# Selective scan: DRAM layout of the step sizes, and the number of transfers that replicate them and the C rows

### What is the reference?

```python
delta = softplus(delta @ W_dt.T + b_dt)             # step sizes, 256 channels
A = -exp(A_log)                                     # 256 channels x 16 states
deltaA = exp(delta[..., None] * A)
BX = delta[..., None] * Bm[:, :, None, :] * xc[..., None]
_, hs = associative_scan(combine, (deltaA, BX), axis=1)   # over 256 steps
y = einsum('bldn,bln->bld', hs, Cm) + Dp * xc
out = y * silu(z) @ W_out.T
```

### What was edited?

`d_dram` gets the shape [2, half, channel modulo eight, 16, step]. The store of the step sizes is made in two transfers, one for each half, that put the channel modulo eight outermost. A half is then replicated into `rep` by one transfer, in which each partition's source is a contiguous 16 KB, in place of eight. The C rows are replicated by one transfer in place of eight. The counts that the semaphore waits compare with follow.

```diff
--- before.py
+++ after.py
@@ -1167,7 +1167,7 @@
         ps_u = ps("ps_us", [P, TPB, DI])
         ps_a = ps("ps_as", [P, CH, L])
         ps_b = ps("ps_bs", [P, CH, L])
-        d_dram = nc.dram_tensor("d_dram", [2, DI, L], FP32).ap()
+        d_dram = nc.dram_tensor("d_dram", [2, CH, C8, MB, L], FP32).ap()
         c_dram = nc.dram_tensor("c_dram", [2, DS, L], FP32).ap()
 
         names = ("s_weights_in", "s_ident_ok", "w_ready", "a_exp_ok", "u_ps", "ut_ok", "s_xt_ps", "s_xt_ok", "b_ps", "b_ok", "conv_ps", "xc_ok",
@@ -1180,7 +1180,6 @@
          yv_ok, gated_ok, out_ps, chain_s, var_ok, pool_s, rstd_ok, x3_ok) = (sem(n) for n in names)
         rep_in = [sem(f"rep_in{h}") for h in range(CH)]
         WEIGHTS = 8
-        FULL = 16 * C8
 
         split = lambda g: (g // UNITS, g % UNITS // KS, g % KS)
 
@@ -1199,30 +1198,29 @@
 
                 def save_c(q):
                     sp.wait_ge(dbc_ok, q + 1)
-                    after(sp, c_in, FULL * (q - 1))
+                    after(sp, c_in, 16 * (q - 1))
                     sp.dma_start(c_dram[q % 2], dbc[DB:DA]).then_inc(c_saved, 16)
 
                 def spread_c(q):
 
                     sp.wait_ge(c_saved, 16 * (q + 1))
-                    after(sp, c_in, FULL * q)
+                    after(sp, c_in, 16 * q)
                     after(sp, prod_ok, UNITS * (q - 2))
-                    for c in range(C8):
-                        sp.dma_start(c_rep[c::C8, q % 3], c_dram[q % 2]).then_inc(c_in, 16)
+                    sp.dma_start(c_rep[:, q % 3], c_dram[q % 2].unsqueeze(1).to_broadcast([DS, C8, L])).then_inc(c_in, 16)
 
                 def save_delta(q):
                     sp.wait_ge(delta_ok, q + 1)
                     after(sp, decay_ok, UNITS * (q - 1))
-                    sp.dma_start(d_dram[q % 2].rearrange("(h p) t -> p h t", p=P), delta[:]).then_inc(d_saved, 16)
+                    for h in range(CH):
+                        sp.dma_start(d_dram[q % 2, h].rearrange("c m t -> m c t"), delta[:, h]).then_inc(d_saved, 16)
 
                 def spread_delta(q, h):
 
                     if h == 0:
-                        sp.wait_ge(d_saved, 16 * (q + 1))
+                        sp.wait_ge(d_saved, 16 * CH * (q + 1))
                     after(sp, decay_ok, UNITS * (q - 1) + KS * (h + 1) if q else 0)
-                    rows = d_dram[q % 2].rearrange("(h m c) t -> h c m t", m=MB, c=C8)
-                    for c in range(C8):
-                        sp.dma_start(rep[c::C8, h], rows[h, c].unsqueeze(0).to_broadcast([DS, MB, L])).then_inc(rep_in[h], 16)
+                    sp.dma_start(rep[:, h].rearrange("p m t -> p (m t)"),
+                                 d_dram[q % 2, h].rearrange("c m t -> c (m t)").unsqueeze(0).to_broadcast([DS, C8, MB * L])).then_inc(rep_in[h], 16)
 
                 for s in range(FIRST, ALL):
                     if (q := due(s, -8)) is not None:
@@ -1249,7 +1247,7 @@
                     q, n = g // UNITS, g % UNITS
                     pool.wait_ge(scan_ok, g + 1)
                     if n == 0:
-                        pool.wait_ge(c_in, FULL * (q + 1))
+                        pool.wait_ge(c_in, 16 * (q + 1))
                     nc.gpsimd.tensor_tensor(hs[:, g % HB], hs[:, g % HB], c_rep[:, q % 3].unsqueeze(1).to_broadcast([P, CT, L]),
                                             ALU.mult).then_inc(prod_ok, 1)
 
@@ -1384,7 +1382,7 @@
 
                 def decays(g):
                     q, h, ks = split(g)
-                    act.wait_ge(rep_in[h], FULL * (q + 1))
+                    act.wait_ge(rep_in[h], 16 * (q + 1))
                     after(act, scan_ok, g - 3)
                     for j in range(CT):
                         at = h * (CBLK // CH) + 4 * j + ks
@@ -1437,7 +1435,7 @@
 
                 def deltas(q):
                     dve.wait_ge(soft_ok, q + 1)
-                    after(dve, d_saved, 16 * q)
+                    after(dve, d_saved, 16 * CH * q)
                     after(dve, u_ok, q)
                     nc.vector.scalar_tensor_tensor(delta[:].rearrange("p h t -> p (h t)"), ps_b[:].rearrange("p h t -> p (h t)"), 0.0, ex[:],
                                                    ALU.max, ALU.add).then_inc(delta_ok, 1)
```

### What does the profiler show before the change?

How to read it: one execution, slowest core, us unless ns; L and a number is a source line. 1 busy time by engine, 2 the same in 40 slices (tenths; PEclk the granted TensorE clock), 3 DMA queues, 4 the chain that set the end, 5 groups by cost and what they waited for, 6 DMA issues and landing times. The chain is left out here.

```text
span 2584.1 us, 62714 instructions
## 1 busy us (share of the span) xinstructions
PE 2184.7 (85%) x22913; PEld 1490.0 (58%) x22913; DVE 2050.3 (79%) x4720; ACT 1842.6 (71%) x5097; POOL 1587.7 (61%) x1218
## 2 busy tenths in 40 slices
PE   6999999999999999899657888788788877457675
PEld 4666666666666666599635555555555555235554
DVE  4777777777778777667679898889889888789995
ACT  4777777787777777656558998999899898323232
POOL 3344444444444455334668889788888888747775
PEclk9999999999999999999879899899999989767788
DMA  3010111111100111223277888878888888300000
GB/s 91 19 23 20 23 23 23 23 23 23 23 19 14 23 26 24 84 79 95 83 140 153 161 168 166 167 153 167 168 160 165 170 168 156 62 0 17 13 17 21
DMA packets 291699, 203.45 MB, mean 79 GB/s; under 512 B 88865, under 2 KB 286018, under 8 KB 291394
## 3 DMA queue, kind: packets, MB, share of 16 engines
q1 hardware_dynamic: 287298, 191.06, 36.0%
q0 software_dynamic: 4096, 8.40, 1.1%
HBM read 167.38 MB, written 31.98 MB: 77 GB/s over the span
## 5 line engine op out<-in xcount | busy, mean ns | idle before, releaser
L1253 POOL TENSOR_TENSOR hs<-hs,c_rep 128x1024 f32<-128x1024 f32 x256 | 602.0, 2366 | 103.2 <-DVE hs L1463 98.8
L1463 DVE TENSOR_TENSOR_SCAN hs<-decay,ps_bx 128x1024 f32<-128x1024 f32 x256 | 580.6, 2274 | 39.9 <-PE ps_bx L1606 24.4
L518 ACT ACTIVATE probs<-neg_s,neg_max 128x256 f32<-128x256 f32 x1024 | 511.9, 502 | 68.0 <-DVE neg_max L609 67.6
L1391 ACT ACTIVATE decay<-rep,a_sb 128x255 f32<-128x255 f32 x1024 | 431.6, 497 | 116.6 <-DMA rep<-d_dram 99.3
L609 DVE CUSTOM_DVE_ANT_0 neg_s<-clipped,ps_rel 128x256 f32<-128x256 f32 x1024 | 368.9, 416 | 170.5 <-DVE clipped L598 140.1
L1606 PE MATMUL ps_bx<-ident_s,w_bx 128*128 128x128 f32 x2048 | 293.4, 290 | 184.2 <-ACT w_bx L1380 114.8
L526 ACT COPY probsT<-ps_T 128x512 f32<-128x512 f32 x512 | 294.8, 576 | 165.4 <-PE ps_T L771 165.4
L598 DVE TENSOR_SCALAR clipped<-ps_qk 128x1024 f32<-128x1024 f32 x256 | 312.0, 1219 | 89.8 <-PE ps_qk L747 85.2
L1606 PEld LDWEIGHTS ps_bx<-ident_s,w_bx 128*128 128x128 f32 x2048 | 248.1, 149 | 233.1 <-ACT w_bx L1380 130.9
L747 PE MATMUL ps_qk<-kT,arena 64*128 64x256 f32 x2048 | 293.8, 406 | 5.5 <-DVE clipped L598 3.5
L758 PE MATMUL ps_rel<-rel_sb,arena 64*32 64x256 f32 x8192 | 281.9, 383 | 5.9 <-POOL arena L422 5.9
(11 more groups left out here) (257 smaller groups left out, 3848.5 us busy)
## 6 DMA issues: line engine op xcount, KB each, us to landing
rep<-d_dram SPq DMA_DIRECT2D x512, 256.0 KB, 7.7
q_c<-q_dram SPq DMA_DIRECT2D x512, 8.0 KB
d_dram<-delta SPq DMA_DIRECT2D x32, 256.0 KB, 5.0
rows_by_expert<-cum SPq DMA_DIRECT2D x20, 256.0 KB, 2.3
rows<-rows_by_expert SPq DMA_DIRECT2D x20, 256.0 KB, 2.8
outputs_by_expert<-y_st SPq DMA_DIRECT2D x20, 256.0 KB
arena<-in_moe_packed_w SPq DMA_DIRECT2D x1, 4624.0 KB, 15.5
x_st<-in_attn_x SPq DMA_DIRECT2D x32, 128.0 KB, 2.1
```

The costliest lines, as they stand in the source:

```text
L518: last = nc.scalar.activation(probs[:, u % 2, n], neg_s[:, u % 2, n], ACT.Exp, scale=-1.0, bias=neg_max[:, u % 2, n:n + 1], accum_out=row_ ...
L1253: nc.gpsimd.tensor_tensor(hs[:, g % HB], hs[:, g % HB], c_rep[:, q % 3].unsqueeze(1).to_broadcast([P, CT, L]), ALU.mult).then_inc(prod_ok, 1)
L1391: last = nc.scalar.activation(decay[:, g % 4, j, 1:], rep[:, h, 4 * j + ks, 1:], ACT.Exp, scale=a_sb[:, 2, at:at + 1])
L1463: nc.vector.tensor_tensor_scan(hs[:, g % HB].rearrange("p j t -> p (j t)"), decay[:, g % 4].rearrange("p j t -> p (j t)"), ps_bx[:, g % 2] ...
```

### How fast was the old version?

| | |
|---|---|
| Time, median of three (us) | 2587.28 (2575.85 to 2589.97) |
| Profiled execution: time, span (us) | 2585.81, 2584.1 |
| Decays of the scan, first and last start (us) | 1318.6, 2222.3 |
| Busy share of the whole span: PE, DVE, ACT, POOL | 85%, 79%, 71%, 61% |
| HBM read, written (MB) | 167.38, 31.98 |
| DMA packets | 291,699, of them 286,018 under 2 KB |
| Issue of one fill transfer of `rep`, min / median / max (ns) | 532 / 611 / 2154 |

### What happened to the run time?

New time over old: 0.9721, so faster.

| | before | after |
|---|---|---|
| Time, median of four runs (us) | 2584.69 (2575.85 to 2589.97) | 2511.89 (2510.29 to 2512.3) |
| Ratio to before, 95% interval | | 0.9721 (0.9692 to 0.975) |
| Profiled execution: span (us) | 2584.1 | 2509.8 |
| First and last start of a scan on VectorE (us) | 1329.1, 2228.6 | 1330.4, 2153.2 |
| A sequence, 8/255 of the time between those (us) | 28.22 | 25.81 |

What follows compares the result with a forecast made beforehand. It took the scan as bound by ScalarE's wait for replicated step sizes, then by near-level engines at 26.0 us a sequence. 71 us plus some 5 for the first fill: 2587 - 76 gives about 2511, weighted to 2515, range 2485 to 2565.

Steps and rivals of the forecast that it cites:

- The bound: Scan stage: engines work 25.4, 25.0 and 24.4 us a sequence; ScalarE's 99.3 us wait keeps 28.3; it settles near 26.0.
- The 71 us forecast for this: Scan stage: saving from the period settling near 26.0 us, as 31 x 2.3 us.
- That wait is made by the DMA-issuing queue: Scan's step-size wait: C issues take 6.44 us, a half's 6.26; store and last piece would each go about 5.5 sooner.
- 305 GB/s: Rate of the weights' load, 4624 KB in 15.5 us, taken for the scan's fills of 2.1 MB a half.
- 7 to 9 us: Time for a half's fill to land in the scan at the weights' rate, before ScalarE comes to it.
- the forecast's own slower case: Scan fills at today's rate: a half takes near 13 us, so some 1 to 2 us of wait would stay.
- about 195: Today's DMA rate in the scan, 163 GB/s at 84% busy, put in GB/s at full busy.
- The rival that one transfer moves under 148 GB/s: Scan fills with 16 KB rows spread badly over DMA engines; at 140 GB/s, 30.0 us a sequence, 2640 us; slower 0.07.
- about 11 us: Scan: time of the other half's four units at the faster pace, while a half's buffer is refilled.
- The first fill's 5 us: Start of the scan stage: the first fill was to save some 5 us.

### Why the forecast met the time and missed the cause

The main cause of the 72.8 us is the new layout of the step sizes in DRAM, which lets their replication read and write long contiguous stretches. With the layout alone (and the store in two, which alone gives nothing: 2585.92 us), and with as many issues of the replications as before, the kernel took 2520.67 us against 2586.31, 65.6 us less. One transfer for the C rows in place of eight gave 17.6 us alone, and 16.7 on top of the layout. One transfer for a half in place of eight cost 7.9 us on top of both (2503.98 to 2511.89), and 6.1 with C in eight. 65.6 and 16.7 less 7.9 make 74.4, near the 72.8 measured.

That the forecast of 2515 us met the measured 2511.89 is in part luck: it put the wait down to issue time, most of whose saving did not come, it took a rate for the fills that was not reached, and it held a half's refill to be more urgent than it is. What the order of the rows in DRAM is worth, the largest part of the gain, it did not ask.

- **The bound was right.** The forecast said that ScalarE, VectorE and GpSimd each work near 25 us a sequence, that ScalarE's wait for the replicated step sizes keeps the period at 28.3, and that it would settle near 26.0. The wait fell from 99.3 to 19.0 us, ScalarE is 98% busy, and the period is 25.81 us. The 71 us forecast for this were 76.7.
- **The step that failed is "That wait is made by the DMA-issuing queue".** The forecast took the issue of the eight C transfers (6.4 us) and of eight transfers a half (6.3 us) for the path, and priced the change by the issues it saves. Of that, C's issues ahead of the store were worth about 17 us and the fills' nothing. With C in one transfer alone the store was issued 1.0 us after the step sizes were ready and not 6.4, yet took 7.6 us to land in place of 5.0, beside a fill in flight, and the next fill started 15.4 us after the one before. What set most of the wait was the transfers' own speed: with the layout alone, and no issue of a replication saved, a transfer of 256 KB landed in 5.9 us in place of 7.7, and ScalarE's wait fell from 99.3 to 27.2 us.
- **The rate that was to make the fill fast was not reached.** The forecast took 305 GB/s from one load of 4.6 KB rows of distinct data and said 7 to 9 us for 2.1 MB. It took 12.3 us, 170 GB/s. That is near the forecast's own slower case, "near 13 us", by which 1 to 2 us of wait would stay; its 13 us go with 163 GB/s, while the "about 195" named beside it gives 10.8. The rival that one transfer moves under 148 GB/s did not come either. The Trainium skill, DMA: Bandwidth & Descriptors, section Anatomy of one DMA, fits the time of one DMA from GpSimd's queue as 2.0 us plus the bytes at 436 GB/s; an estimate by that is 6.8 us, and the trace here, from the sync engine's queue beside other transfers, does not bear it out (12.3 us).
- **A second error hid the first.** The forecast had "about 11 us" for the refill of a half, the time in which the other half's four units run. That is too short. From the end of a half's last decays to its next first ones lie the other half's four units and the step to the one behind them: 1524.62 to 1539.64 us in the trace after, 15.0 us. So 12.3 us fit where 7 to 9 had been thought needed.
- **What the layout changes, as far as the runs go.** Cut into rows of 1 KB on the buffer's side, the layout lost 17.0 of its 65.6 us (2537.71); rows of 4 KB lost 2.8 (2523.43). Cut apart in DRAM by 1280 bytes it lost 33.3 (2553.97). With rows 8 KB apart it lost all and 385 us more than that (2967.5 against 2582.5 for the kernel before, measured beside it). So the rows' size in the buffer is the small part, and where the rows lie in DRAM the large one. The old order, rows 8 KB apart but the eight transfers reading neighbours in turn, was only 26.8 us slower than the one with 1280 bytes (2580.81 against 2553.97). No run separates how much of that is the distance and how much the turn, or whether 8 KB is slow as a distance or as a power of two. Nor is it shown what the DMA engines wait for when far rows leave them idle.
- **The first fill's 5 us did not reach the end.** Counted from the first store of C rows (1292.06 us before, 1289.42 after), the first decays start after 20.7 us in place of 26.6, but the first scan after 41.0 in place of 37.1. VectorE's timeline after shows it held by gathered rows that came late beside two transfers of 2 MB:

```profile
1317.87 0.69 DVE L140 TENSOR_TENSOR hs<-hs,share_all 128x512 f32<-128x512 f32 x1 [13.56 <-DMA hs<-outputs_by_expert,slot_i]
```

  The same instruction waited 8.65 us before:

```profile
1315.61 0.69 DVE L140 TENSOR_TENSOR hs<-hs,share_all 128x512 f32<-128x512 f32 x1 [8.65 <-DMA hs<-outputs_by_expert,slot_i]
```

  With the fill in eight transfers it waited 8.91 us and the first scan came after 38.0 us. Those 3.0 us and the 3.5 us by which its scans' stretch is shorter (819.3 against 822.8) make up 6.5 of the 7.9 us by which eight transfers beat one. With C in eight too, the instruction waited 11.52 us with the fill in one transfer and 9.05 with it in eight.

### What carries over to other kernels?

A store that is read back many times is worth laying out so that each reader's source is contiguous: the layout was worth 65.6 us here, where fewer issues for the C rows were worth about 17 and one big fill in place of eight cost 6 to 8. Before a queue's issue time is counted as the path, ask whether data of the transfers ahead are still in flight when the queue is free, since a later store or load can land later beside them. In this kernel one large transfer also delayed small ones: with C in eight, the store landed in 7.3 us behind fills in one transfer and in 3.8 behind fills in eight, and at the scan's start a gather on GpSimd's queue came late. The latency of a replicated load should be taken from a replicated load, not from a plain load of distinct rows.

### What did the runs show of the hardware?

- The same 4.2 MB a sequence in rows of 1 KB, in the stretch 1500 to 2100 us: 174 GB/s at a busy share of 0.91 with the source contiguous, 171 at 0.94 with the source's rows 1280 bytes apart, 114 at 0.61 with rows 8 KB apart, where eight issues took the queue 12 to 16 us in place of 5. GB/s is the kernel's pace here, not the most that the engines can move. The Trainium skill, DMA: Bandwidth & Descriptors, section Latency and other measured facts, tells of copies that slow down at row pitches of large powers of two (207 GB/s at 512 KiB, 103 at 4 MiB). No run here has such pitches; a slow copy is seen here at 8 KB already, where the eight transfers read separate stretches; where they read neighbours in turn, as in the kernel before, the same distance went at 165 GB/s.
- TensorE's mean granted clock in the scan rose from 0.93 to 0.98, so more of the stretch ran at 2.4 GHz and less at 1.2, though the engine is busier (171 in place of 164 of 200 us). Its waits before a unit's first transposes, for ScalarE's products, were up to 7.5 us before and at most 2.9 after. With the layout alone it was 0.98 too, with C alone 0.95, with far rows 0.80. What of the gain this gave was not tried; a transpose took 281 ns in the mean after and 290 before.
